# Local attention: value matmuls of the older pair issued ahead of the scores of the new pair

## The diff under test

In each even step, TensorE's value matmuls of items t-6 and t-5 are issued ahead of the scores of items t and t+1 instead of behind them. No other engine's program differs.

```diff
             def step(n, p, after):
                 for t in range(LAST_STEP + 1):
+                    if LAG_PV < t <= ITEMS + LAG_PV and t % 2 == 0:
+                        weighted_values(n, t - LAG_PV - 1)
                     if t < ITEMS and t % 2 == 0:
                         scores(n, t)
                         scores(n, t + 1)
-                    if LAG_PV < t <= ITEMS + LAG_PV and t % 2 == 0:
-                        weighted_values(n, t - LAG_PV - 1)
                     if LAG_T <= t < ITEMS + LAG_T:
                         transposed_probs(n, t - LAG_T)
```

## The program it belongs to

```python
def local_attention(q, k, v):
    b, h, n, d = q.shape
    w = n // WINDOW
    bq = q.reshape(b, h, w, WINDOW, d) * QK_SCALE
    ...
    bk, bv = (look_around(bk), look_around(bv))   # own window and the one before
    ...
    sim = jnp.einsum('bhwid,bhwjd->bhwij', bq, bk)
    mask = (i < j) | (i > j + WINDOW) | (j == -1)
    sim = jnp.where(mask, -jnp.finfo(sim.dtype).max, sim)
    attn = jax.nn.softmax(sim, axis=-1)
    out = jnp.einsum('bhwij,bhwjd->bhwid', attn, bv)
    return out.reshape(b, h, n, d)
```

## Where the time went without the edit

| | us |
|---|---|
| median of 3 executions | 3759.42 (3753.97 to 3759.57) |
| profiled execution, its time | 3756.38 |
| its span | 3754.6 |
| TensorE matmuls busy | 3437.1 (92%) |
| TensorE weight loads busy (beside them) | 2596.1 (69%) |
| VectorE busy | 1694.3 (45%) |
| ScalarE busy | 1271.9 (34%) |
| GpSimd busy | 895.3 (24%) |

### Its profile

How to read it: one execution, slowest core, us unless ns; L and a number is a source line. 1 busy time by engine, 2 the same in 40 slices (tenths; PEclk the granted TensorE clock), 3 DMA queues, 4 the chain that set the end, 5 groups by cost and what they waited for, 6 DMA issues and landing times. The chain is left out here.

```text
span 3754.6 us, 54174 instructions
## 1 busy us (share of the span) xinstructions
PE 3437.1 (92%) x18464; PEld 2596.1 (69%) x18464; DVE 1694.3 (45%) x3634; ACT 1271.9 (34%) x3140; POOL 895.3 (24%) x785
## 2 busy tenths in 40 slices
PE   7898896999999959999999979999999599999998
PEld 5666665666666647777777756666666477777776
DVE  4555554555555544333333245555555443333332
ACT  4445453444445421111111144444454111111111
POOL 2111115444444433000000044444444330000000
PEclk9999997999999979999999989999999799999999
DMA  2111102000000031000000020000000321111110
GB/s 78 62 46 43 64 32 89 23 24 23 24 24 24 12 107 59 25 27 22 25 28 25 15 78 24 24 24 21 24 26 12 104 59 29 27 23 22 27 28 12
DMA packets 105994, 137.42 MB, mean 37 GB/s; under 512 B 21994, under 2 KB 50650, under 8 KB 105708
## 3 DMA queue, kind: packets, MB, share of 16 engines
q1 hardware_dynamic: 101100, 125.29, 10.2%
q0 software_dynamic: 4608, 8.39, 1.5%
HBM read 83.33 MB, written 50.33 MB: 36 GB/s over the span
## 5 line engine op out<-in xcount | busy, mean ns | idle before, releaser
L19 PE MATMUL up_mlp<-hT_hi_mlp,w_hi_mlp 128*128 128x512 f32 (+1 forms) x1408 | 562.0, 399 | 15.1 <-DVE hT_lo_mlp L1401 11.3
L20 PE MATMUL up_mlp<-hT_lo_mlp,w_hi_mlp 128*128 128x512 f32 (+1 forms) x1408 | 559.5, 397 | 0.0
L21 PE MATMUL up_mlp<-hT_hi_mlp,w_lo_mlp 128*128 128x512 f32 (+1 forms) x1408 | 558.9, 397 | 0.0
L1409 DVE SCALAR_TENSOR_TENSOR u_mlp<-up_mlp,b_col_mlp,gelu_mlp 128x512 f32<-128x512 f32 (+1 forms) x176 | 132.2, 751 | 881.0 <-ACT gelu_mlp L1352 881.0
L1352 ACT ACTIVATE gelu_mlp<-up_mlp,b_col_mlp 128x512 f32<-128x512 f32 (+1 forms) x176 | 120.9, 687 | 1024.0 <-PE up_mlp L21 1023.9
L1033 DVE CUSTOM_DVE_ANT_0 score_att<-s_bank_att,mask_att,rnorm_att 128x384 f32<-128x384 f32 (+2 forms) x512 | 247.6, 514 | 300.5 <-PE s_bank_att L875 269.7
L963 ACT ACTIVATE prob_att<-score_att,low_att 128x384 f32<-128x384 f32 (+2 forms) x512 | 273.6, 535 | 318.6 <-DVE low_att L1033 267.9
L19 PE MATMUL gen_att<-w_hi_att,hT_hi_att 128*128 128x512 f32 x768 | 326.9, 426 | 28.5 <-ACT qT_att L946 17.7
L791 POOL TENSOR_TENSOR rot_cos_att<-raw_att,tab_att 128x512 f32<-128x512 f32 x128 | 170.4, 1331 | 715.8 <-ACT raw_att L941 715.8
L19 PEld LDWEIGHTS up_mlp<-hT_hi_mlp,w_hi_mlp 128*128 128x128 f32 (+1 forms) x1408 | 261.5, 186 | 91.7 <-DVE hT_lo_mlp L1401 15.0
L20 PE MATMUL gen_att<-w_lo_att,hT_hi_att 128*128 128x512 f32 x768 | 311.0, 405 | 0.0
(11 more groups left out here) (154 smaller groups left out, 6032.8 us busy)
## 6 DMA issues: line engine op xcount, KB each, us to landing
z_att<-z SPq DMA_DIRECT2D x16, 1024.0 KB, 5.6
y<-z_att SPq DMA_DIRECT2D x64, 256.0 KB, 2.0
y_mlp<-y SPq DMA_DIRECT2D x16, 1024.0 KB
w_raw_mlp<-in_L_ffn_w_dram SPq DMA_DIRECT2D x60, 256.0 KB, 3.7
x_cross<-in_x_dram SPq DMA_DIRECT2D x8, 1024.0 KB, 6.1
out_dram<-x_cross SPq DMA_DIRECT2D x32, 256.0 KB, 2.1
z<-z_cross SPq DMA_DIRECT2D x32, 256.0 KB, 2.1
z<-y_mlp SPq DMA_DIRECT2D x32, 256.0 KB, 2.2
```

The costliest lines, as they stand in the source:

```text
L19: pe.matmul(out, lhs_hi, rhs_hi, start=first, stop=False)
L20: pe.matmul(out, lhs_hi, rhs_lo, start=False, stop=False)
L21: return pe.matmul(out, lhs_lo, rhs_hi, start=False, stop=last)
L1409: dve.scalar_tensor_tensor(out=u[0:r, :], in0=bank[pair_of(p, place(c, last))][0:r, :], scalar=b1_col[0:r, 0, c:c + 1], in1=gelu[0:r, :], ...
```

## A guess before measuring

The prediction took TensorE, working in program order, to bound the attention stages. Waits for VectorE's copy in four steps, 3.4 us per sequence, made 54 us over 8 sequences and 2 layers, taken as 50: 3809 us, range 3780 to 3834.

## On the chip

New time over old: 1.0195, so slower.

The kernel with the change takes 3830.13 us (median of 4 executions, 3826.72 to 3832.75), beside 3756.69 us for the kernel before on the same chip: a ratio of 1.0195, 95% interval 1.0177 to 1.0213. It is slower by 73 us. The profiled spans are 3830.1 and 3754.6 us, 75.5 us apart. The mean granted clock of TensorE is 0.966 of full speed against 0.963, so the clock did not make the kernel slower. It gave a little back: by the two means, (1 - 0.963) x 3754.6 - (1 - 0.966) x 3830.1 = 8.7 us, an estimate that takes TensorE to be busy in all of the slower stretches.

A forecast was written before the change was run, and what follows sets the result against it.

The forecast's parts named there:

- VectorE's copy comes last, behind both score passes: In even steps, VectorE's program puts the odd item's copy behind both score passes; at step 18 it ended 2.8 us after first scores.
- four steps have too little other work to cover the copy: Steps 14, 18, 22 and 24 have little or no filler, losing about 0.9, 0.9, 0.7 and 0.9 us: 3.4 us per sequence.
- the copy's wait: TensorE's wait for VectorE's copy, ahead of the scores: 3.4 us per sequence, 54 us over 8 sequences and 2 layers.
- losses might overlap: Allowance on the summed waits: 54 us taken as 50, as a part may overlap.
- the value matmuls could fill the scores' own wait and win time: Rival at the scores' 26.0 us wait: early copies, at most 10.6 us back, 3749 us; chance of over 0.2% faster 0.04.

## Afterwards

### Why the prediction was right in its direction, and short in its size

The prediction gave 3809 us with a range of 3780 to 3834 us; measured were 3830 us, 73 us over the kernel before.

**The main cause of the outcome.** TensorE works through its program in order. In each even step it issues the scores of two new items and the value matmuls of an older pair, and the value matmuls wait for a copy that VectorE makes only behind both score passes of a pair. Moved ahead of the new scores, that wait holds up the scores too: TensorE's idle time ahead of the value matmuls rose from 1.7 to 94.1 us, while the scores' own wait fell only from 26.0 to 5.0 us. Shown by two runs. With the value matmuls working on the pair one step older, whose copies are long made, the same order took 3783.3 us, against 3764.4 us for that older pair behind the scores, so that about 55 of the 73 us go with the wait; the other 19 us or so go with the order itself. With only VectorE's copy moved up between its two score passes, the changed kernel took 3802.5 us, 28 us less, and the idle time ahead of the value matmuls fell to 58.1 us.

**That VectorE's copy comes last, behind both score passes: right.** For the value matmuls of step 18, VectorE's second score pass started at 853.39 us and the copy at 853.94 us, right behind it; the copy ended at 854.36 us, and the value matmuls started at 854.50 us. The Trainium skill, page "PSUM — Partial Sum Buffer", section "Engine vs sequencer instructions", says that the queues of VectorE, ScalarE and GpSimd are strict first-in-first-out and that matmuls start and complete in program order. The trace agrees: in the kernel with the copy between the two score passes and the value matmuls behind the scores, VectorE idled 1.02 us for the copy's transposes while the second score pass stood behind the copy.

**That four steps have too little other work to cover the copy: nearly right.** The prediction saw steps 14, 18, 22 and 24 and put 0.9, 0.9, 0.7 and 0.9 us on them, 3.4 us per sequence. In the trace, on the mean of the 16 sequences, steps 12 and 14 together lost 0.46 us, step 18 lost 1.02, step 22 lost 0.82 and step 24 lost 1.26, together 3.56 us, or 57 us in all. The sum is near, but two terms off it balance: step 14 was put too high (in the kernel before, its scores took 1.10 us instead of 0.70, a stall that was not taken off) and step 24 too low. With the order changed only in steps 12, 14, 18, 22 and 24 the kernel lost 63 us; changed only in the others it lost 18 us.

**The step that failed: the sum had the copy's wait as its only term.** The value matmuls also stood between the new scores and later work that waits for VectorE or ScalarE. The third hidden-state transpose of step 25 waits for a bank that VectorE frees 4 us behind the scores of step 24; without the value matmuls in between, its wait rose from 0.65 to 1.42 us in the sequences that another one follows (10.6 us in all by the waits; it rose by the same 10.6 us when the order alone was changed with the pair one step older). At step 26 0.82 us was lost on the mean, mostly this. Another 0.23 us was lost at step 20, where the projection of step 19 waits longer for ScalarE, and 0.33 us in steps 27 to 32, whose cause was not traced. These come to 1.38 us per sequence, 22 us over 16, which the prediction put at nothing. The clock gave 6 us of it back at step 16, where the long group ahead ran slower in four sequences of the kernel before (granted clock 0.72 to 0.76 against 1.00): 57 + 22 - 6 = 73 us, of the 75.5 us between the profiled spans. Then the prediction took 4 us off because losses might overlap; no row shows such an overlap. Its range held the result, near the upper end, because the range was wide and not because these waits were in the sum.

**That the value matmuls could fill the scores' own wait and win time: it does not carry.** Even where their copies were long made, only 5.8 us of the scores' wait for VectorE were won (28.1 to 22.3 us), and 22.5 us were lost at the transposes and projections further on.

**What stays open.** The 18 us lost with the order changed only in the other steps were 18 us by the medians and 17.4 by the spans; the trace shows a shortened distance between two pairs of scores in three places (steps 12, 18 and 22), but they were not tested one by one. Nor is it shown why the kernels differ in granted clock (0.958 to 0.968 over their executions). By estimates from the means this is worth up to some 20 us between two kernels, so differences of that size between these runs are not due to the waits alone; the 73 us of the change are not in doubt, as its clock was the higher one.

### What to carry to other kernels

On an engine that works in order, moving a group of instructions moves its waits too. List what each group waits for, find that item's place in the other engine's program, and issue the group whose releaser comes first there first. Work that waits for nothing is cover: before moving it, look at every later wait that it now shortens, not only at the one next to it. And an order on one engine is to be judged together with the order on the engine that feeds it; with VectorE's copy one place earlier, the order that had cost 73 us cost nothing (3802.5 against 3812.9 us).

### What the runs showed that was not expected

- Stalls hide in busy time. Two scores that take 0.92 us unhindered are recorded as 1.41 us when the second waits for its bank. Over the run the scores' busy time was 206.3 us before, 194.6 us in the change and 249.2 us with the copy between the passes and the value matmuls behind, for the same 1024 matmuls.
- The granted clock differs from order to order with the same work: 0.966 to 0.967 in the change, 0.958 to 0.961 with the copy between the passes and the value matmuls behind. The 1152 transposes of the probabilities were recorded with 200.5 us busy in the first and 205.2 us in the second. A difference of 10 us between two such kernels cannot be read without the clock.
- Two halves of a change need not split its effect: order changed in five steps 63 us, in the others 18 us, the whole 73 us, with single steps that do not add up.
- VectorE is busy for 45% of the span, and still the place of one 0.4 us copy in its program moved the kernel by 28 us in one direction (value matmuls ahead) and by 55 us in the other (behind), of which some 18 us are the clock, by an estimate from the mean granted clocks.
